# Grouped attention with V stationary and P in two float32r parts, its output projection and residual in the same stage

## The chip, the cores and the metric

One core of one Trainium2 chip runs the whole program. The metric is the device time of one execution in microseconds. Three runs of the kernel before took 4271.28, 4275.6 and 4275.38 us, with a median of 4275.38 us.

## What is computed

The program is a network of four layers over x of 4 x 1024 tokens and 256 features. Only the end of the last layer is touched by the change. Its attention is grouped and causal, and its result is projected, weighed by a gated layer and added to x:

```
xn     = layernorm(x3)
q,k,v  = rope(xn Wq), rope(xn Wk), xn Wv     8 query heads, 4 key/value heads, 128 wide
P      = softmax(causal(q k^T / sqrt(128)))  for each of 4 batches and 8 heads, 1024 x 1024
o      = concat_heads(P v)                   4 x 1024 x 1024
out    = x3 + g * (o Wo)                     Wo is 1024 x 256
g      = silu(gated(xn; Wg, Wu, Wd))         the gated layer, hidden size 768
```

## The kernel before

The program is a row of stages. Each stage has its own tiles and semaphores, and ends with all engines at a barrier, so no work of one stage overlaps that of another. The last layer has four of them: `n3` (normalization and the q, k, v products), `a3` (attention), `f3` (gated layer), `n4` (output projection and residual). Results pass between stages through HBM.

`a3` is `attention_stage` (L765). A unit is one key/value head of one batch with its two query heads; there are 16 units. A slot is one block of 128 queries of one head against the 1 to 8 key blocks that the causal mask leaves; there are 16 slots in a unit, in the order of blocks 0, 7, 1, 6, 2, 5, 3, 4. For a slot of nb key blocks the work is:

- scores (L883): q and k are each kept as a high and a low float32r part, and three products (`PAIRS`) are summed, for up to 512 keys at a time. A rest that is just 128 keys wide is done in plain float32 instead, which the trace shows as two records. The mask is added by a bfloat16 matmul (L886).
- the maximum (L994, DVE), exp with its row sum (L952, ACT);
- nb transposes of 128x128 (L899) into one of two PSUM banks `T`, and copies of each group of up to four blocks to `pT`, by ACT (L962) or DVE (L1003) in turn;
- P V (L909): P^T is stationary, V moves, plain float32, two records for a block, into one of two banks `O`;
- the division by the row sum (L1008, L1011, DVE) and a store of 64 KB to `o3`.

The order of the work is written out by hand: each engine runs scores of slot s+2, transposes of slot s+1 and values of slot s, each in one fixed order, and an engine runs strictly in its order.

`n4` is `update_stage` (L92). For each of 8 chunks of 512 tokens it loads o, x and g, transposes o (32 transposes, L211, copied by ACT at L243), multiplies by Wo in plain float32 (64 records, L218) and updates x on DVE (L267, L274).

Names of the trace: `a_` stands for a stage's own tiles (`a_SC` scores, `a_T` transposes, `a_pT` P^T, `a_O` P V), `n_` and `f_` likewise.

## Time and profile before

| what | value |
|---|---|
| median of 3 runs | 4275.38 us |
| the profiled execution | 4279.36 us |
| its span in the trace | 4277.6 us |
| PE busy over the span | 3378.9 us (79%) |
| DVE, ACT, POOL busy over the span | 2037.3, 1572.9, 568.5 us |
| granted TensorE clock, mean | 0.897 |
| `a3`, first DMA to the first DMA of `f3` | 3179.98 to 3868.24 us |
| `f3`, likewise to `n4` | 3868.24 to 4095.67 us |
| `n4`, to the end of the span | 4095.67 to 4277.6 us |

How to read it: a stage begins with its first DMA issue on SP's queue. PE's busy time is that of matmul records, whose ends are modelled and overlap, so rates are read from the distance between starts. A granted clock of 1.00 is 2.4 GHz, 0.50 is 1.2 GHz.

### The profile page before, as it was taken

How to read it: one execution, taken by the hardware profiler on the slowest of the kernel's cores; microseconds unless marked ns; L12 is line 12 of the kernel's file. 1: busy time of each engine (PE TensorE's matmuls, PEld its weight loads, DVE VectorE, ACT ScalarE, POOL GpSimd, SP SyncE). 2: the span in 40 equal slices, each digit the busy share in tenths (PEclk: the TensorE clock that was granted, in tenths of full speed). 3: DMA queues.
4: the chain of work that ended last, by engine and by line, in shares of the span. 5: the costliest groups of instructions: out<-in, count | busy, mean ns of one | idle time of the engine just before them, and what ended most of it. 6: DMA issues, size and time to landing. Idle time of an engine off the chain costs nothing. (4 is left out here: it accounts for less than half of the span.)

```text
span 4277.6 us, 66572 instructions
## 1 busy us (share of the span) xinstructions
PE 3378.9 (79%) x24040; PEld 2511.0 (59%) x24040; DVE 2037.3 (48%) x3232; ACT 1572.9 (37%) x3016; POOL 568.5 (13%) x342
## 2 busy tenths in 40 slices
PE   7998966588887555868888828947869999998978
PEld 6787855244343444734434325626768888887867
DVE  3333247566663640656767400026856666663201
ACT  4323322266565221316655602111114454443312
POOL 0111334100000000000000030023431111112200
PEclk9999988699998776969999958978989999999999
DMA  6212047755441124985445043347662222221055
GB/s 226 83 48 69 29 142 252 112 72 74 66 63 38 45 54 133 317 174 74 69 69 70 15 155 114 123 132 226 192 169 65 83 65 84 65 65 67 29 148 147
DMA packets 428046, 451.64 MB, mean 106 GB/s; under 512 B 99869, under 2 KB 352736, under 8 KB 425328
## 3 DMA queue, kind: packets, MB, share of 16 engines
q1 hardware_dynamic: 424752, 440.79, 40.0%
q0 software_dynamic: 3072, 7.83, 0.6%
q8 instruction: 147, 2.41, 0.3%
q14 instruction: 75, 0.61, 0.1%
HBM read 248.75 MB, written 190.89 MB: 103 GB/s over the span
## 5 line engine op out<-in xcount | busy, mean ns | idle before, releaser
L1455 DVE TENSOR_REDUCE a_pm<-a_SC 128x2 f32<-128x1024 f32 (+3 forms) x640 | 694.7, 1116 | 353.6 <-PE a_SC L1306 208.5
L1416 ACT ACTIVATE a_pT<-a_ST 128x512 f32<-128x512 f32 (+2 forms) x1280 | 642.2, 555 | 437.2 <-PE a_ST L1344 277.3
L1306 PE MATMUL a_SC<-a_ks,a_qs 64*128 64x512 f32 (+3 forms) x1536 | 344.2, 453 | 109.0 <-DMA a_maskTh<-in_maskTh 68.7
L909 PE MATMUL a_O<-a_v,a_pT 128*128 128x128 f32 (+1 forms) x2816 | 415.5, 295 | 0.0
L952 ACT ACTIVATE a_prob<-a_SC,a_nmax 128x1024 f32<-128x1024 f32 (+7 forms) x288 | 225.6, 783 | 495.9 <-DVE a_nmax L994 464.6
L1336 PE MATMUL a_ST<-a_qs,a_ks 64*128 64x512 f32 (+3 forms) x1536 | 318.7, 419 | 110.6 <-ACT a_pT L1416 97.0
L909 PEld LDWEIGHTS a_O<-a_v,a_pT 128*128 128x128 f32 x2816 | 373.4, 192 | 11.5
L883 PE MATMUL a_SC<-a_kp,a_qp 128*128 128x512 f32 (+2 forms) x1344 | 349.2, 392 | 29.1 <-DVE a_kp L1027 22.7
L1306 PEld LDWEIGHTS a_SC<-a_ks,a_qs 64*128 64x128 f32 x1536 | 156.2, 200 | 363.3 <-DVE a_pm L1455 176.5
L1358 PE MATMUL a_OT<-a_pT,a_vp 128*32 128x512 f32 (+3 forms) x3072 | 343.3, 520 | 27.1 <-ACT a_osb L1421 21.7
L994 DVE TENSOR_REDUCE a_nmax<-a_SC 128x1 f32<-128x1024 f32 (+7 forms) x288 | 232.3, 807 | 154.1 <-PE a_SC L886 81.1
L518 PE MATMUL n_R<-n_xs,n_w 128*128 128x512 f32 x1152 | 292.0, 409 | 8.5 <-DVE n_xs L637 8.5
L883 PEld LDWEIGHTS a_SC<-a_kp,a_qp 128*128 128x128 f32 x1344 | 234.9, 193 | 65.4 <-issue 32.9
L1336 PEld LDWEIGHTS a_ST<-a_qs,a_ks 64*128 64x128 f32 x1536 | 155.7, 192 | 192.2 <-ACT a_pT L1416 172.4
L518 PEld LDWEIGHTS n_R<-n_xs,n_w 128*128 128x128 f32 x1152 | 222.0, 197 | 55.4 <-DVE n_xs L637 10.3
L899 PE MATMUL a_T<-a_ident,a_prob 128*128 128x128 f32 x1408 | 205.4, 276 | 39.8 <-ACT a_prob L952 38.9
L1662 DVE TENSOR_TENSOR f_h<-f_U,f_sg 128x512 f32<-128x512 f32 x96 | 66.3, 691 | 270.4 <-ACT f_sg L1629 270.4
L750 POOL TENSOR_TENSOR n_fin<-n_tc,n_ts 128x1024 f32<-128x1024 f32 x64 | 164.9, 2583 | 213.6 <-DVE n_ts L649 204.8
L1041 POOL TENSOR_TENSOR a_qp<-a_q,a_qp 128x1024 fp32r<-128x1024 f32 (+1 forms) x33 | 84.8, 2571 | 764.6 <-ACT a_qp L946 764.6
L899 PEld LDWEIGHTS a_T<-a_ident,a_prob 128*128 128x128 f32 x1408 | 153.7, 141 | 51.1 <-ACT a_prob L952 42.4
L1590 PE MATMUL f_G<-f_x,f_wg 128*128 128x512 f32 x576 | 150.2, 397 | 40.6 <-DVEq L1683 37.5
L1696 POOL TENSOR_TENSOR f_h<-f_h 128x512 fp32r<-128x512 f32 x96 | 123.1, 1289 | 419.4 <-ACT f_h L1621 419.4
(221 smaller groups left out, 4957.1 us busy)
## 6 DMA issues: line engine op xcount, KB each, us to landing
a_qs<-q_parts SPq DMA_DIRECT2D x192, 128.0 KB, 7.1
a_ks<-k_parts SPq DMA_DIRECT2D x192, 128.0 KB, 7.6
n_g<-g SPq DMA_DIRECT2D x32, 512.0 KB, 6.6
r_w<-in_re_w SPq DMA_DIRECT2D x16, 1024.0 KB, 8.5
q<-n_fin SPq DMA_DIRECT2D x64, 256.0 KB, 3.4
a_q<-q SPq DMA_DIRECT2D x32, 512.0 KB, 4.2
o<-a_o SPq DMA_DIRECT2D x256, 64.0 KB, 1.5
n_o<-o SPq DMA_DIRECT2D x32, 512.0 KB, 8.0
```

What stands on the lines that cost most here:

```text
L518: last = pe.matmul(R[(n * PJ + j) % len(R)][:, x], wt[a][:, c, at:at + P], xs[b][:, n % 2, c, :], start=term == terms[0], stop=term == ter ...
L750: pool.tensor_tensor(fin[:, j % 2], tc[:, m % 2], ts[:, m % 2], ALU.add).then_inc(f_ready, 1)
L883: last = pe.matmul(SC[k][:, lo:hi], q[:, u, h, c, qb * P:(qb + 1) * P], key[:, u, c, lo:hi], start=term == terms[0], stop=term == terms[-1 ...
L899: last = pe.transpose(T[m % 2][:, b % 4 * P:(b % 4 + 1) * P], prob[:, k, b * P:(b + 1) * P], ident[:])
L909: last = pe.matmul(O[k][:], pT[:, k, b, :], vt[:, u, b, :], start=(b == 0), stop=(b == nb[s] - 1))
L952: act.activation(prob[:, k, 0:nb[s] * P], SC[k][:, 0:nb[s] * P], ACT.Exp, bias=nmax[:, k:k + 1], accum_out=rsum[:, s % 4:s % 4 + 1]).then_ ...
L994: dve.tensor_reduce(nmax[:, k:k + 1], SC[k][:, 0:nb[s] * P], AX, ALU.max, negate=True).then_inc(m_ready, 1)
L1306: last = pe.matmul(bank_of(q)[:, t, x * w:(x + 1) * w], qs[rows, u, s, qb * P:(qb + 1) * P], ks[rows, u, s, lo:hi], start=True, stop=not o ...
L1336: last = pe.matmul(ST[m % len(ST)][:, x * w:(x + 1) * w], ks[rows, u, ss[x], kb * P:(kb + 1) * P], qs[rows, u, ss[x], lo:lo + w], start=Tr ...
L1358: last = pe.matmul(OT[32 * j:32 * j + 32, lo - h * HALF:HALF], vp[:, u % 2, kb, j, :], pT[:, s % NBUF, j // RT, j % RT, 0:w], start=(kb == ...
L1416: act.activation(dst, src, ACT.Exp).then_inc(e_ready, 1)
L1455: dve.tensor_reduce(dst, src, AX, ALU.max).then_inc(sc_used, 1)
```

## The change

`update_stage` goes; `grouped_attention_stage` takes the place of `attention_stage` for the last layer, and the gated layer `f3` runs ahead of it, since its g is needed in the new stage. The tensor `o3` is gone. The other stages are the same.

In the new stage P V is turned round: V is stationary, kept as high and low float32r parts, and P^T moves, also in two parts, 256 queries (a pair of slots) at a time; so the result O is transposed already, with features on partitions, and needs no transposes ahead of the projection. ACT copies every group of transposes to the high part of `pT`, and DVE subtracts to get the low part. The last key block of a pair moves 128 columns. The inverse row sums are brought along the free axis by two transposes of a broadcast (L1037), copied by DVE to `rT`, and multiplied with O to `oT`. `oT` is cut in two (ACT `op[0]`, POOL `op[1]`), and six float32r matmuls of 256 columns (L1050) project it and sum both heads in one bank `SO`; DVE adds that to the running sum `acc`, and POOL makes x + g * acc after the last unit of a batch. Scores always use three float32r products, for a rest of 128 keys too. Slots of a unit now come as nb = 1, 2, 1, 2, 3, 4, 3, 4, 5, 6, 5, 6, 7, 8, 7, 8: for each pair k = 0 to 3 of query blocks head 0, then head 1. There is one bank pair-wide `O` and not two, `T` still has two banks. Each engine has one order of steps, written as below: at step r scores of slot r+6, the second or first half of P V of a pair, on odd steps the projection of the pair before, then transposes of slot r+5.

```diff
+def grouped_attention_stage(nc, name, consts, qT, kT, v, w_o, x_in, g_in, x_out, batches, groups):
...
+        H = 2
+        SU = H * QB
+        NS = groups * SU
+        W2 = 2 * P
+        raw = st.sb("raw", [P, R, S])
...
+        pT = [st.sb(f"pT{x}", [P, 2, QB, W2], F32R) for x in range(2)]
...
+        xo = st.sb("xo", [P, 2, 2, D])
+        SC = [st.ps(f"SC{k}", (P, S)) for k in range(2)]
+        T = [st.ps(f"T{k}") for k in range(2)]
+        O = st.ps("O", (P, 2, W2))
...
+        def where(s):
+            u, r = divmod(s, SU)
+            k, r = divmod(r, 4)
+            return u, k, r // 2, r % 2
+        nb = [2 * where(s)[1] + where(s)[3] + 1 for s in range(NS)]
+        ng = [(b + 3) // 4 for b in nb]
+        SC_AT, T_AT, LEAD_IN, CUT_AT = 6, 5, 6, SU + 3
...
+            def scores(i, s):
...
+                w = nb[s] * P
+                for lo in range(0, w, 512):
+                    hi = min(w, lo + 512)
+                    for x, y in PAIRS:
+                        last = pe.matmul(SC[k][:, lo:hi], qp[x][:, u % 2, h, qb * P:(qb + 1) * P], kp[y][:, u % 2, lo:hi],
+                                         start=(x, y) == PAIRS[0], stop=(x, y) == PAIRS[-1] and hi < w)
+                    if hi == w:
+                        last = pe.matmul(SC[k][:, w - P:w], identb[:], mask[:], start=False, stop=True)
+                last.then_inc(s_ready, 1)
+            def transposes(i, s):
+                n, k = i * NS + s, s % 2
+                pe.wait_ge(p_ready, n + 1 + 2)
+                for g in range(ng[s]):
+                    m = gbase[s] + g
+                    pe.wait_ge(pt_lo, i * G + m + 1)
+                    for b in range(g * 4, min(nb[s], g * 4 + 4)):
+                        last = pe.transpose(T[m % 2][:, b % 4 * P:(b % 4 + 1) * P], prob[:, k, b * P:(b + 1) * P], ident[:])
+                    last.then_inc(t_ready, 1)
+
+            def attend(i, p, half):
+                u, pair, h, _ = where(2 * p)
+                n = i * NP + p
+                if half == 0:
+                    if p % (SU // 2) == 0:
+                        pe.wait_ge(lo_ready, i * (groups * R) + (u + 1) * R)
+                    pe.wait_ge(o_used, n + 1)
+                kbs = 2 * pair + 2
+                for b in range(kbs)[half * kbs // 2:(half + 1) * kbs // 2]:
+                    if b == half * kbs // 2 or b == 4:
+                        pe.wait_ge(pt_lo, i * G + gbase[2 * p + 1] + b // 4 + 1 + 2)
+                    a = 1 if b == kbs - 1 else 0
+                    for x, y in PAIRS:
+                        pe.matmul(O[:, 0, a * P:W2], vp[x][:, u % 2, b, :], pT[y][:, p % 2, b, a * P:W2],
+                                  start=b == 0 and (x, y) == PAIRS[0], stop=b == kbs - 1 and (x, y) == PAIRS[-1])
+                if half == 1:
+                    pe.wait_ge(r_ready, n + 1)
+                    for a in range(2):
+                        last = pe.transpose(O[:, 1, a * P:(a + 1) * P], rinv[:, p % 2, a:a + 1].broadcast_to([P, P]), ident[:])
+                    last.then_inc(o_ready, 1)
+
+            def project(i, p):
+                u, _, h, _ = where(2 * p)
+                n = i * NP + p
+                if p == 0:
+                    pe.wait_ge(wo_lo, 1)
+                pe.wait_ge(op_lo, n + 1 + 2)
+                if h == 0:
+                    pe.wait_ge(so_used, i * NQ_ + p // 2 + 1)
+                for a in range(2):
+                    for x, y in PAIRS:
+                        last = pe.matmul(SO[:, a, :], op[x][:, p % 2, a * P:(a + 1) * P], wop[y][:, u * H + h, :],
...
+            def step(i, r, more):
+                at(scores, i, r + SC_AT, NS, more)
+                if r % 2 == 1:
+                    at(attend, i, (r + 3) // 2, NP, more, 0)
+                else:
+                    at(attend, i, (r + 2) // 2, NP, more, 1)
+                if r % 2 == 1:
+                    at(project, i, (r - 1) // 2, NP, more)
+                at(transposes, i, r + T_AT, NS, more)
...
+            def exps(i, s):
+                n, k = i * NS + s, s % 2
+                act.wait_ge(m_ready, n + 1)
+                act.wait_ge(t_ready, i * G + (gbase[s - 1] + 2 if s else 0))
+                act.activation(prob[:, k, 0:nb[s] * P], SC[k][:, 0:nb[s] * P], ACT.Exp, bias=nmax[:, k:k + 1],
+                               accum_out=rsum[:, s % 4:s % 4 + 1]).then_inc(p_ready, 1)
+
+            def turned(i, s):
+                p, a = divmod(s, 2)
+                act.wait_ge(o_ready, i * NP + p + 1)
+                for g in range(ng[s]):
+                    m = gbase[s] + g
+                    lo, hi = g * 4, min(nb[s], g * 4 + 4)
+                    act.wait_ge(t_ready, i * G + m + 1 + 2)
+                    act.copy(pT[0][:, p % 2, lo:hi, a * P:(a + 1) * P],
+                             T[m % 2][:, 0:(hi - lo) * P].rearrange("p (b q) -> p b q", q=P)).then_inc(pt_hi, 1)
+
+            def outputs(i, p):
+                n = i * NP + p
+                act.wait_ge(o_used, n + 1 + 1)
+                act.wait_ge(projected, n + 1)
+                act.copy(op[0][:, p % 2], oT[:, p % 2]).then_inc(op_hi, 1)
...
+            def step(i, r, more):
+                at(exps, i, r + SC_AT, NS, more)
+                if r % 2 == 0:
+                    at(outputs, i, (r + 2) // 2, NP, more)
+                at(turned, i, r + T_AT, NS, more)
+                at(cuts, i, r + CUT_AT, NS, more)
...
+            def maxima(i, s):
+                n, k = i * NS + s, s % 2
+                dve.wait_ge(s_ready, n + 1)
+                dve.tensor_reduce(nmax[:, k:k + 1], SC[k][:, 0:nb[s] * P], AX, ALU.max, negate=True).then_inc(m_ready, 1)
+
+            def inverses(i, p):
+                dve.wait_ge(p_ready, i * NS + 2 * p + 2 + 2)
+                dve.reciprocal(rinv[:, p % 2, :], rsum[:, 2 * p % 4:2 * p % 4 + 2]).then_inc(r_ready, 1)
+            def turned(i, s):
+                p, a = divmod(s, 2)
+                for g in range(ng[s]):
+                    m = gbase[s] + g
+                    lo, hi = g * 4, min(nb[s], g * 4 + 4)
+                    dve.wait_ge(pt_hi, i * G + m + 1)
+                    cols = (slice(None), p % 2, slice(lo, hi), slice(a * P, (a + 1) * P))
+                    dve.tensor_tensor(pT[1][cols], T[m % 2][:, 0:(hi - lo) * P].rearrange("p (b q) -> p b q", q=P), pT[0][cols],
+                                      ALU.subtract).then_inc(pt_lo, 1)
+
+            def normalise(i, p):
+                n = i * NP + p
+                dve.wait_ge(o_ready, n + 1 + 2)
+                dve.wait_ge(op_lo, n + 1)
+                dve.wait_ge(o_used, n + 1)
+                dve.tensor_copy(rT[:], O[:, 1]).then_inc(rt_copied, 1)
+                dve.wait_ge(rt_copied, n + 1)
+                dve.tensor_tensor(oT[:, p % 2], O[:, 0], rT[:], ALU.mult).then_inc(o_used, 1)
+
+            def total(i, q):
+                n = i * NQ_ + q
+                u, k = divmod(q, QB // 2)
+                tile = acc[:, 2 * k:2 * k + 2, :]
+                if u == 0:
+                    dve.wait_ge(updated, i * (QB // 2) + k + 1)
+                    last = dve.tensor_copy(tile, SO[:])
+                else:
+                    dve.wait_ge(so_used, n + 1 - QB // 2 + 1)
+                    last = dve.tensor_tensor(tile, SO[:], tile, ALU.add)
+                last.then_inc(so_used, 1)
...
+            def step(i, r, more):
+                at(maxima, i, r + SC_AT, NS, more)
+                if r % 2 == 1:
+                    at(inverses, i, (r + 3) // 2, NP, more)
+                else:
+                    at(normalise, i, (r + 2) // 2, NP, more)
+                at(turned, i, r + T_AT, NS, more)
+                if r % 4 == 3:
+                    at(total, i, (r - 3) // 4, NQ_, more)
...
+            def outputs(i, p):
+                pool.wait_ge(op_hi, i * NP + p + 1)
+                pool.tensor_tensor(op[1][:, p % 2], oT[:, p % 2], op[0][:, p % 2], ALU.subtract).then_inc(op_lo, 1)
...
+            def update(i, q):
+                    pool.wait_ge(xg_in, i * 32 + 32)
+                pool.wait_ge(so_used, i * NQ_ + q + 1 + 1)
+                pool.tensor_tensor(prod[:], acc[:, tile, :], gt[:, tile, :], ALU.mult).then_inc(pool_self, 1)
+                pool.wait_ge(xo_stored[k % 2], i * (16 * (QB // 4)) + k // 2 * 16)
+                pool.wait_ge(pool_self, n + 1)
+                pool.tensor_tensor(xo[:, k % 2], prod[:], xt[:, tile, :], ALU.add).then_inc(updated, 1)
...
-    v3, o3 = scratch("v3", (B, NK, S, P)), scratch("o3", (B, NQ, S, P))
+    v3 = scratch("v3", (B, NK, S, P))
...
     enter_stage(nc, "n3", a, tiles(x2), a["w3"], NQ // 2, NK // 2, NK * P, float(np.float32(1.0 / np.sqrt(128.0))), qk3, head_major(v3),
                 x_out=tiles(x3), xnT=xnT, o_in=token_major(on), w_o=a["wo2"], g_in=tiles(g), tables=(a["cos128"], a["sin128"]))
-    attention_stage(nc, "a3", a, q3.rearrange("(u h) p s -> u h p s", h=NQ // NK), k3, v3.rearrange("b k s n -> (b k) s n"),
-                    o3.rearrange("b (k h) s n -> (b k) h s n", h=NQ // NK), B * NK, NQ // NK, 1, P, True)
     swiglu_stage(nc, "f3", xnT, a["wg3"], a["wu3"], a["wd3"], tiles(g))
-    update_stage(nc, "n4", a, tiles(x3), x_out=tiles(out.rearrange("b s d -> (b s) d")), o_in=head_major(o3), w_o=a["wo3"],
-                 o_chunks=NQ, g_in=tiles(g))
-
+    by_batch = [ap.rearrange("(b s) d -> b s d", b=B) for ap in (x3, g)]
+    grouped_attention_stage(nc, "a3", a, q3.rearrange("(u h) p s -> u h p s", h=NQ // NK), k3, v3.rearrange("b k s n -> (b k) s n"),
+                            a["wo3"], *by_batch, out, B, NK)
 def shape_constants():
```

The order of instructions as built. First TensorE before, a stretch in `a3` (`a_SC` scores, `a_T` transposes, `a_O` P V):

```order
L883 MATMUL a_SC<-a_kp,a_qp 128x512 x6
L886 MATMUL a_SC<-a_mask,a_identb 128x128
L899 MATMUL a_T<-a_ident,a_prob 128x128
L909 MATMUL a_O<-a_v,a_pT 128x128 x5
L883 MATMUL a_SC<-a_kp,a_qp 128x256 x3
L886 MATMUL a_SC<-a_mask,a_identb 128x128
L899 MATMUL a_T<-a_ident,a_prob 128x128 x8
```

And TensorE after, one pair of slots of the new stage (`a_SO` projection; L1037 spreads the inverse sums):

```order
L1032 MATMUL a_O<-a_pT,a_vp 128x256 x9
L1050 MATMUL a_SO<-a_wo,a_op 128x256 x6
L1016 MATMUL a_T<-a_ident,a_prob 128x128 x5
L1003 MATMUL a_SC<-a_kp,a_qp 128x512 x3
L1003 MATMUL a_SC<-a_kp,a_qp 128x384 x3
L1006 MATMUL a_SC<-a_mask,a_identb 128x128
L1032 MATMUL a_O<-a_pT,a_vp 128x256 x6
L1032 MATMUL a_O<-a_pT,a_vp 128x128 x3
L1037 MATMUL a_O<-a_ident,a_rinv 128x128 x2
L1016 MATMUL a_T<-a_ident,a_prob 128x128 x6
L1003 MATMUL a_SC<-a_kp,a_qp 128x512 x6
L1006 MATMUL a_SC<-a_mask,a_identb 128x128
```

Before, a slot's P V follows the transposes of the next slot. Now the second half of a pair's P V, its inverse sums, the transposes of the next pair's second slot and one slot's scores come in this order, and the next pair's P V behind them.

ACT after, near the end of a unit in the new stage (`a_op` is the high part of the normalized O):

```order
L1084 ACTIVATE a_prob,a_rsum<-a_SC,a_nmax 128x896
L1101 CAST a_op<-a_oT 128x256
L1094 CAST a_pT<-a_T 128x4x128
L1094 CAST a_pT<-a_T 128x2x128
L1084 ACTIVATE a_prob,a_rsum<-a_SC,a_nmax 128x1024
L1094 CAST a_pT<-a_T 128x4x128
L1094 CAST a_pT<-a_T 128x3x128
L1084 ACTIVATE a_prob,a_rsum<-a_SC,a_nmax 128x896
L1101 CAST a_op<-a_oT 128x256
L1094 CAST a_pT<-a_T 128x4x128 x2
```

On ACT nothing of O stood in the row before. Now the cast of the normalized O of a pair stands ahead of the copies of the next pair's second slot.

DVE after, the same stretch:

```order
L1131 TENSOR_REDUCE a_nmax<-a_SC 128x1
L1152 COPY a_rT<-a_O 128x256
L1154 TENSOR_TENSOR a_oT<-a_O,a_rT 128x256
L1144 TENSOR_TENSOR a_pT<-a_T,a_pT 128x4x128
L1144 TENSOR_TENSOR a_pT<-a_T,a_pT 128x2x128
L1131 TENSOR_REDUCE a_nmax<-a_SC 128x1
L1135 RECIPROCAL a_rinv<-a_rsum 128x2
L1144 TENSOR_TENSOR a_pT<-a_T,a_pT 128x4x128
L1144 TENSOR_TENSOR a_pT<-a_T,a_pT 128x3x128
L1166 TENSOR_TENSOR a_acc<-a_SO,a_acc 128x512
```

On DVE the low parts of `pT` stand behind the two instructions that normalize O on one step, and behind the next maximum on the other.

## Rows read from the trace of the kernel before

**Rows 1.** windows: stretch, length, busy PE, PEld, DVE, ACT, POOL; granted clock; DMA share, GB/s
```profile
3250.00:3260.00 10.00, 7.89 (x50) 7.00 (x49) 3.90 (x9) 2.66 (x7) 0.00 (x0) 0.83 0.29 87
3300.00:3868.00 568.00, 528.48 (x4096) 477.86 (x4094) 351.79 (x821) 276.52 (x636) 91.92 (x39) 1.00 0.23 70
4118.00:4278.00 160.00, 143.25 (x740) 121.21 (x739) 20.87 (x24) 31.15 (x58) 0.00 (x0) 0.99 0.55 150
1400.00:1700.00 300.00, 166.56 (x768) 136.93 (x768) 123.49 (x229) 70.21 (x209) 0.00 (x0) 0.73 0.27 72
```

**Rows 2.** timeline (start, length, engine, line, operation, count): borders of `a3`, `f3`, `n4`
```profile
3179.98 0.35 SPq L833 DMA_DIRECT2D a_ident<-in_ident  x1
...
3194.82 0.77 PE L883 MATMUL a_SC<-a_k,a_q 128*128 128x128 f32 x2 [26.65 <-DVE a_kp L1027]
...
3868.24 0.40 SPq L1558 DMA_DIRECT2D f_xT<-xnT  x1
...
4095.67 0.36 SPq L159 DMA_DIRECT2D n_ident<-in_ident  x1
...
4272.25 1.22 DVE L274 TENSOR_TENSOR n_xnew<-n_x,n_tmp 128x1024 f32<-128x1024 f32 x1
```

**Rows 3.** the branch that ACT passes once in each unit of `a3`
```profile
L943 ACTq FUSED_REGOPS  x14: 37/37/37, 3218.2 to 3761.2; - x14
```

**Rows 4.** timeline of `a3`, TensorE records: scores, mask, transposes, P V
```profile
3449.15 1.63 PE L883 MATMUL a_SC<-a_kp,a_qp 128*128 128x512 f32 x6
...
3450.63 0.23 PE L886 MATMUL a_SC<-a_mask,a_identb 128*128 128x128 bf16 x1
...
3456.24 1.95 PE L909 MATMUL a_O<-a_v,a_pT 128*128 128x128 f32 x16
...
3457.95 0.77 PE L883 MATMUL a_SC<-a_kp,a_qp 128*128 128x384 f32 x3
...
3458.56 0.23 PE L886 MATMUL a_SC<-a_mask,a_identb 128*128 128x128 bf16 x1
...
3458.63 0.93 PE L899 MATMUL a_T<-a_ident,a_prob 128*128 128x128 f32 x7
...
3459.40 0.61 PE L909 MATMUL a_O<-a_v,a_pT 128*128 128x128 f32 x4
```

**Rows 5.** timeline of `f3`: the down products, float32r, 256 columns
```profile
4073.57 17.53 PE L1604 MATMUL f_D<-f_wd,f_h 128*128 128x256 f32 x144 [0.40 <-PE f_U L1590]
```

**Rows 6.** `a3` by form, 3400 to 3460 us: count, busy us, mean ns, idle before
```profile
L1003 DVE COPY a_pT<-a_T 128x512 f32<-128x512 f32 x9 | 6.2, 685 | 2.9 <-PE a_T L899 2.9
...
L962 ACT COPY a_pT<-a_T 128x512 f32<-128x512 f32 x8 | 4.6, 581 | 0.7 <-PE a_T L899 0.6
...
L994 DVE TENSOR_REDUCE a_nmax<-a_SC 128x1 f32<-128x1024 f32 x3 | 3.7, 1225 | 2.4 <-PE a_SC L886 2.4
L952 ACT ACTIVATE a_prob<-a_SC,a_nmax 128x1024 f32<-128x1024 f32 x3 | 3.3, 1114 | 7.3 <-DVE a_nmax L994 7.3
...
L1003 DVE COPY a_pT<-a_T 128x256 f32<-128x256 f32 x3 | 1.2, 415 | 0.0
L952 ACT ACTIVATE a_prob<-a_SC,a_nmax 128x128 f32<-128x128 f32 x3 | 1.1, 367 | 2.7 <-PE a_T L899 2.7
L962 ACT COPY a_pT<-a_T 128x256 f32<-128x256 f32 x3 | 1.1, 366 | 0.0
...
L994 DVE TENSOR_REDUCE a_nmax<-a_SC 128x1 f32<-128x128 f32 x3 | 0.8, 281 | 0.0
```

**Rows 7.** instructions by form in `f3`: ACT's cast and DVE's product of 512 columns
```profile
L1662 DVE TENSOR_TENSOR f_h<-f_U,f_sg 128x512 f32<-128x512 f32 x48 | 33.1, 691 | 134.9 <-ACT f_sg L1629 134.9
L1621 ACT CAST f_h<-f_h 128x512 fp32r<-128x512 f32 x48 | 29.5, 614 | 2.0 <-DVE f_h L1662 2.0
```

**Rows 8.** timeline of `a3`: a maximum and the exp that waits for it
```profile
3440.95 0.96 DVE L994 TENSOR_REDUCE a_nmax<-a_SC 128x1 f32<-128x768 f32 x1 [0.46 <-PE a_SC L886]
...
3442.03 0.90 ACT L952 ACTIVATE a_prob<-a_SC,a_nmax 128x768 f32<-128x768 f32 x1 [1.58 <-DVE a_nmax L994]
```

383 lines of the change are left out of this document (190 added, 193 removed).

## The prediction

> **What bounds the kernel now.** I read the borders of the stages first, then the windows of each stage, then single slots in the timeline. The reader should see that the change reaches two stages only. `a3` takes 3868.24 − 3179.98 = 688.3 us, and `n4` takes 4277.6 − 4095.67 = 181.9 us [rows 2]; together 870.2 us. `f3`, 227.4 us, is only moved ahead, with the same input and the same instructions, and I cost that at nothing: barriers part the stages, so nothing covers it and nothing can be lost. In `a3` TensorE is busy 528 of 568 us at a granted clock of 1.00, in `n4` 143 of 160 us, while DVE is busy 62% and ACT 49% of `a3` [rows 1]. So both stages are TensorE's. A unit of `a3` takes (3761.2 − 3218.2) / 13 = 41.8 us [rows 3]. The question for the new stage is whether TensorE still sets its pace.
>
> **TensorE's work.** Prices are distances between starts. Scores of three blocks take 0.61 us to the mask, of eight blocks 1.48, so about 0.17 for each block more; mask and switch to transposes take 0.07; seven transposes take 0.77, or 0.11 each; sixteen plain P V records take 1.71, or 0.107 each [rows 4]. A float32r product of 256 columns takes 17.53 / 144 = 0.12 us [rows 5].
> Float32r with 128 moving columns does not occur by itself before. Below, it can cost a quarter of a 512-column product, 0.054 us; above, no more than such a product whole, 0.216 (1.48 us less the switch, by six) [rows 4]. I take 0.11, since transposes and plain records of the same width, each with its own weight load, all come every 0.11.
> For a head (nb = 1 to 8), before: scores 7.5 us, transposes 36 x 0.11 = 4.0, P V 72 x 0.107 = 7.7: 19.2. After: scores 7.8 (three products of 128 for the rests of nb = 1 and 5), transposes 4.0, P V 16 x 3 x 0.12 + 4 x 3 x 0.11 = 7.1, inverse sums 8 x 0.11 = 0.9, projection 24 x 0.12 = 2.9: 22.7. Before, two heads were 38.4 us of work in a unit of 41.8, so waits add 9%. If TensorE set the pace again, the new stage would need 16 x 45.4 x 1.09 = 792 us and its ends.
>
> **The round that replaces it.** I think it doesn't set the pace, because of the order on ACT and DVE. Behind the second half of a pair's P V stand, one after another: DVE copies the inverse sums (256 columns), DVE multiplies, ACT casts `op`, ACT copies the first group of the next pair's second slot, DVE subtracts to get its low part. Only then may TensorE begin the next pair's P V; and that pair's second half starts the same again. TensorE has just the transposes and scores of one slot each to lay over it.
> The chain, from the last issued matmul: end of the record 0.16 (a transpose is shown 0.16 longer than its distance, 0.93 against 0.77 for seven [rows 4]), hop 0.06, copy 0.41, hop 0.04, product 0.42, hop 0.07, cast 0.30, ACT copy 0.58, hop 0.04, subtraction 0.69, hop 0.08: 2.85 us. The copy of 256 columns is 415 ns and the ACT copy of 512 is 581 [rows 6]; the subtraction is priced as DVE's product of 512 columns with one operand in PSUM, 691 [rows 7], and at 256 columns as the copy; the cast is ACT's 614 for 512 [rows 7] less 256 columns at (1114 − 367) / 896 ns [rows 6], less 0.1 that overlaps the next instruction. The hop from DVE to ACT is 0.12 at its longest [rows 8]. Where the next second slot has two blocks, copy and subtraction are of 256 columns: 2.37 us.
> The rest of the round is TensorE's, in its order: P V of the pair, projection 0.72, transposes and scores (with the mask) of a first slot of 2k+1 blocks, inverse sums 0.22:
> k = 0: 0.69 + 0.72 + 0.11 + 0.53 + 0.22 = 2.27, with the chain 4.64.
> k = 1: 1.41 + 0.72 + 0.33 + 0.67 + 0.22 = 3.35, with the chain 6.20.
> k = 2: 2.13 + 0.72 + 0.55 + 1.17 + 0.22 = 4.79, with the chain 7.64.
> k = 3: 2.85 + 0.72 + 0.77 + 1.37 + 0.22 = 5.93, with the chain 8.78.
> Sum 27.3 for a head, 54.5 for a unit. TensorE's whole work is 45.4 of it; the other half of transposes and scores lies under the chain.
> DVE has its own way from one subtraction to the next copy of the inverse sums: second group, maximum of the second slot, exp and copy on ACT, two subtractions, every second pair the running sum, maximum of a first slot. With eight blocks: 0.61 + 1.33 + 1.11 + 0.62 + 1.09 + 0.61 + 1.01 = 6.4, against TensorE's 5.9. The pairs where that is longer add 0.3 to 0.6 us each, 2.0 in a unit by the same sum over the eight pairs. So 56.5 x 16 = 904 us.
>
> **Ends and clock.** From `a3`'s first DMA to its first matmul 14.8 us pass [rows 2]. The new stage needs only q, k and constants for it but queues 5 MB; I take 14, between 10 and 20. Its end has cast, low part, projection, sum, two POOL products of 1.3 us and a store, 9 us, of which the last pair's missing scores give 4 back. In sum 19 us.
> In `a3` the clock fell only in single windows, as 0.83 over 10 us where TensorE had waited [rows 1]; in the new stage TensorE works 80% of the time, and two thirds in pairs of one and two blocks. I charge one such dip for each unit, 1 us of the path, 16 in all; between 0 and 50.
> Sum: 904 + 19 + 16 = 939 us for 870.2, +69 us. The profiled execution took 4279.36 us, 1.8 more than its span and 4.0 above the median; the difference is put on the median: 4275.4 + 69 = 4344 us.
> **Costed at nothing:** the 256 stores of 64 KB to `o3` and its loads, which go away (the DMA share of `a3` is 0.23 [rows 1]); the x and g loads of a whole batch on SP behind four stores, which have three units' time; ACT's cuts of about 1 us, which stand in small slots after the copy and ahead of an exp that waits for DVE anyway; POOL's cuts and low parts of `op`, used three steps later. If that cover went, each cut would cost its 1 us, 64 in all.
>
> **The rule on banks.** The row shows P V of the next slot beginning at once behind transposes, with two `O` banks [rows 4]. The new stage has one. The Trainium skill (Perfetto Trace Analysis, Matmuls) says that independent groups of matmuls should rotate through PSUM banks, so that emptying one overlaps filling the next, which speaks against this change. By the bank alone I get little: DVE has emptied it 1.2 us after the last matmul, and TensorE has 0.73 us or more of other work, so under 1 us a unit: 792 + 19 + 16 = 827 us for the stage, 43 less than before, 4232 us. The order of ACT and DVE costs more than the bank.
>
> **Rivals.**
> A, TensorE sets the pace, faster. Its place is the next pair's P V: if the low part is there when transposes and scores end (chain below 0.7 to 2.4 us), the stage is 792 + 19 = 811 us, −59, so 4216 us. For it speaks that TensorE has the largest sum, 45.4 us a unit against 36 for DVE and 33 for ACT. Against it speaks the fixed order. The Trainium skill (Perfetto Trace Analysis, Identifying the Most-Contended Engine) takes the busiest engine as the one to look at, and by that it is this rival. Chance 0.12.
> B, the clock. A stage with TensorE busy 56% was granted 0.73 [rows 1]. At 0.90 the 16 x 32.7 = 523 us of matmuls on the path grow by 52: 4275 + 53 + 52 = 4380 us. Chance 0.10.
> C, float32r of 128 columns does not run as hoped: 18 such products a head lie on the path. At 0.216 they add 18 x 32 x 0.106 = 61 us: 4405 us. Chance 0.08. At 0.054 they would give 32 back, which is the range's.
> D, the chain is partly shorter and the two cancel, 4275 us. Chance 0.04.
>
> **The numbers.** The forecast has 0.66. Its range goes down by 32 (128 columns), 13 (0.1 us of hops in 128 rounds) and 16 (no dip) to about 4283, and up by the clock's and C's bounds to 4392. A difference of 0.2% (9 us) is about what a measurement of this kernel can tell. Faster: A and half of D, 0.14. Within: half of D and the forecast's low tail, 0.05. Slower: 0.81.
>
> **What would show it.** Right: the new stage takes about 939 us; TensorE waits for the low part of `pT` (L1144) ahead of P V (L1032), some 1 to 1.6 us for each of 128 pairs; ACT waits for `oT` ahead of L1101; a unit takes 55 to 58 us; DVE is at about 65%. Wrong: no wait ahead of L1032 and a unit of 50 us or less is A; a clock below 0.95 in the steady part is B; L1032 of 128 columns every 0.2 us is C.

## The result, and the profile after

| what | before | after |
|---|---|---|
| median | 4274.33 us (4 runs, 4271.28 to 4275.6) | 4353.4 us (4 runs, 4348.01 to 4353.74) |
| span of the profiled execution | 4277.6 us | 4351.6 us |
| mean granted TensorE clock | 0.897 | 0.897 |
| DMA | 451.64 MB | 418.83 MB |

The ratio is 1.0182, with a 95% interval from 1.0168 to 1.0197: 79 us slower. The forecast was +69 us.

The borders of the stages, in the timeline, as [rows 2] give them for before (start, length, engine, line, operation, count):

```profile
3169.78 0.38 SPq L1738 DMA_DIRECT2D f_xT<-xnT  x1
...
3398.27 0.36 SPq L952 DMA_DIRECT2D a_raw<-q  x1
```

The new stage takes 4351.6 − 3398.27 = 953.3 us where `a3` and `n4` took 870.2 [rows 2]: +83.1. `f3`, moved, takes 3398.27 − 3169.78 = 228.5 us after 227.4. It starts 3868.24 − 3169.78 = 698.5 us earlier than before; of that 688.3 is `a3`, which no longer stands ahead of it, and 10.2 us is gained in stages that the change doesn't touch. Profiled executions differ by more than that there: in the runs of this document in which `f3` stands ahead, its first DMA comes anywhere from 3163.81 to 3187.06 us. The whole comes to +74 in the spans.

The cast of `k` that ACT passes once in a unit, counted over the stage (count, duration, first and last start), answers to the branch of [rows 3]:

```profile
L1078 ACT CAST a_kp<-a_raw x15: 1048/1050/1051, 3422.8 to 4233.5; 128x1024 fp32r<-128x1024 f32 x15
```

A unit takes (4233.5 − 3422.8) / 14 = 57.9 us. The forecast had 56.5 and 1.0 for the clock.

The waits, from 3399 to 4351 us (engine and instruction, what it waited for, us in total, times, longest):

```profile
DVE a_pT L1144 <- ACT a_pT L1094: 363.3, 256, 3.4
ACT a_prob L1084 <- DVE a_nmax L1131: 340.4, 238, 3.5
PE a_O L1032 <- DVE a_pT L1144: 164.0, 128, 2.4
...
ACT a_op L1101 <- DVE a_oT L1154: 43.0, 55, 6.8
...
DVE a_rT L1152 <- PE a_O L1037: 22.5, 55, 1.7
```

TensorE waits ahead of the first P V of each of the 128 pairs, 164.0 / 128 = 1.28 us, and behind the stage's first unit nowhere else for long. One such wait with the chain in front of it, in the timeline:

```profile
3867.69 0.40 PE L1037 MATMUL a_O<-a_ident,a_rinv 128*128 128x128 f32 x2
...
3867.93 1.04 PE L1016 MATMUL a_T<-a_ident,a_prob 128*128 128x128 f32 x8
...
3868.13 0.42 DVE L1152 COPY a_rT<-a_O 128x256 f32<-128x256 f32 x1 [0.35 <-PE a_O L1037]
...
3868.59 0.43 DVE L1154 TENSOR_TENSOR a_oT<-a_O,a_rT 128x256 f32<-128x256 f32 x1
...
3869.05 0.41 ACT L1101 CAST a_op<-a_oT 128x256 fp32r<-128x256 f32 x1 [0.70 <-DVE a_oT L1154]
...
3869.36 1.07 ACT L1094 CAST a_pT<-a_T 128x512 fp32r<-128x512 f32 x2
...
3869.97 1.29 DVE L1144 TENSOR_TENSOR a_pT<-a_T,a_pT 128x512 fp32r<-128x512 f32 x2 [0.96 <-ACT a_pT L1094]
...
3870.72 1.70 PE L1032 MATMUL a_O<-a_pT,a_vp 128*128 128x256 f32 x12 [1.33 <-DVE a_pT L1144]
```

The reader should follow the starts: the copy of the inverse sums at 3868.13, the product, the cast of `op` that ACT makes first, then ACT's copy of a `T` bank that has long been full, then DVE's low part, then P V at 3870.72. That is 2.59 us, where the forecast's terms from the copy on add to 2.63. Nothing in the data joins the first half of that chain to the second; ACT's order does.

Not every round closes like this one. In the chain of work that ended last, followed back through the whole stage, DVE's low part releases P V 111 times; past the other pairs it runs on DVE and ACT. In 65 of the 111 the copy of the inverse sums that leads to it started right behind TensorE's matmuls, as here. In 13 DVE came to that copy late, from a maximum, and in 33 the chain ran through a maximum and an exp to ACT's copy. In these 46 the order of DVE and ACT held TensorE up by its other way round, from one subtraction through maximum and exp to the next. Both ways end in ACT's copy and the low part. The last two wait lines say the same: DVE waits for the inverse sums in 55 of 128 pairs, ACT for `oT` in 55.

The windows (stretch, length, busy PE, PEld, DVE, ACT, POOL, then granted clock and DMA share, GB/s), the steady part first, then around the border between two units:

```profile
3450.00:4250.00 800.00, 653.79 (x4750) 594.08 (x4749) 453.40 (x938) 412.06 (x938) 239.26 (x189) 0.97 0.15 47
3880.00:3885.00 5.00, 2.65 (x18) 1.95 (x16) 2.46 (x8) 3.19 (x9) 3.06 (x2) 1.00 0.02 5
3885.00:3890.00 5.00, 3.28 (x14) 2.98 (x15) 1.72 (x5) 1.08 (x3) 4.43 (x3) 0.67 0.03 8
3890.00:3895.00 5.00, 3.84 (x27) 3.25 (x27) 2.02 (x5) 2.50 (x6) 1.14 (x2) 0.98 0.65 182
```

TensorE is busy 82% of the time, at 0.97. Where the pairs of one and two blocks follow each other it was busy 2.65 of 5 us, then the granted clock fell: in windows of 1 us it is 0.50 from 3887 to 3890, that is 1.2 GHz. (This dip also has the border of the loop over batches ahead of it, where TensorE stood 2.77 us; most dips have not.) Of the 800 windows of 1 us between 3450 and 4250, 50 have a granted clock under 0.75, that is nearer 1.2 than 2.4 GHz. They are called low below. They lie in 14 separate dips: one for each unit, as forecast. `a3` went at 1.00 in 568 us [rows 1].

### The profile page after: what moved, and what is told of

It is laid out like the page before. It is cut to its first block and busy times, and to the rows that moved or that the text cites. A ratio compares the mean times of both kernels' runs of the same rounds, so it can differ in the third digit from the quotient of the medians.

```text
span 4351.6 us, 66210 instructions
## 1 busy us (share of the span) xinstructions
PE 3358.8 (77%) x23976; PEld 2505.7 (58%) x23976; DVE 2132.3 (49%) x3337; ACT 1690.5 (39%) x3289; POOL 741.6 (17%) x518
## 2 busy tenths in 40 slices
DMA packets 357826, 418.83 MB, mean 96 GB/s; under 512 B 95246, under 2 KB 282449, under 8 KB 355041
## 5 line engine op out<-in xcount | busy, mean ns | idle before, releaser
L1032 PE MATMUL a_O<-a_pT,a_vp 128*128 128x256 f32 (+1 forms) x1920 | 289.4, 293 | 164.0 <-DVE a_pT L1144 164.0
L1516 PE MATMUL a_ST<-a_qs,a_ks 64*128 64x512 f32 (+3 forms) x1536 | 318.1, 418 | 111.0 <-ACT a_pT L1596 97.2
L1144 DVE TENSOR_TENSOR a_pT<-a_T,a_pT 128x512 fp32r<-128x512 f32 (+3 forms) x384 | 202.2, 555 | 363.3 <-ACT a_pT L1094 363.3
L1032 PEld LDWEIGHTS a_O<-a_pT,a_vp 128*128 128x128 f32 x1920 | 249.8, 194 | 180.8 <-DVE a_pT L1144 132.6
L1084 ACT ACTIVATE a_prob<-a_SC,a_nmax 128x128 f32<-128x128 f32 (+7 forms) x256 | 190.1, 743 | 340.4 <-DVE a_nmax L1131 340.4
L1003 PE MATMUL a_SC<-a_kp,a_qp 128*128 128x512 f32 (+3 forms) x1152 | 284.0, 375 | 17.1 <-DVE a_kp L1172 12.0
L1003 PEld LDWEIGHTS a_SC<-a_kp,a_qp 128*128 128x128 f32 x1152 | 198.3, 200 | 38.8 <-DVE a_kp L1172 12.2
L1463 POOL COPY a_vp<-a_vin 128x512 f32<-128x512 f32 x32 | 19.7, 616 | 1063.3 <-PE a_OT L1538 999.8
L1131 DVE TENSOR_REDUCE a_nmax<-a_SC 128x1 f32<-128x128 f32 (+7 forms) x256 | 191.7, 749 | 12.6 <-PE a_SC L1006 12.5
L1094 ACT CAST a_pT<-a_T 128x512 fp32r<-128x512 f32 (+3 forms) x384 | 170.7, 480 | 68.4 <-PE a_T L1016 68.1
```

What stands on the lines that cost most here:

```text
L1003: last = pe.matmul(SC[k][:, lo:hi], qp[x][:, u % 2, h, qb * P:(qb + 1) * P], kp[y][:, u % 2, lo:hi], start=(x, y) == PAIRS[0], stop=(x, y) ...
L1032: pe.matmul(O[:, 0, a * P:W2], vp[x][:, u % 2, b, :], pT[y][:, p % 2, b, a * P:W2], start=b == 0 and (x, y) == PAIRS[0], stop=b == kbs - 1 ...
L1084: act.activation(prob[:, k, 0:nb[s] * P], SC[k][:, 0:nb[s] * P], ACT.Exp, bias=nmax[:, k:k + 1], accum_out=rsum[:, s % 4:s % 4 + 1]).then_ ...
L1094: act.copy(pT[0][:, p % 2, lo:hi, a * P:(a + 1) * P], T[m % 2][:, 0:(hi - lo) * P].rearrange("p (b q) -> p b q", q=P)).then_inc(pt_hi, 1)
L1131: dve.tensor_reduce(nmax[:, k:k + 1], SC[k][:, 0:nb[s] * P], AX, ALU.max, negate=True).then_inc(m_ready, 1)
L1144: dve.tensor_tensor(pT[1][cols], T[m % 2][:, 0:(hi - lo) * P].rearrange("p (b q) -> p b q", q=P), pT[0][cols], ALU.subtract).then_inc(pt_l ...
```

## The experiments

The theory: what costs is the order on ACT and DVE, which puts the output of one pair into the chain of the next pair's P V. Rivals: TensorE's own work sets the pace, or the single bank `O` does. Distances from the changed kernel are differences of two ratios times 4274 us. A microsecond at 1.2 GHz costs at most half a microsecond, so the low windows, scaled from 800 us to the whole stage, tell about how much of a distance can at most be the clock's. Line numbers move by some lines in edited kernels.

### One slot further ahead

```
-        SC_AT, T_AT, LEAD_IN, CUT_AT = 6, 5, 6, SU + 3
+        SC_AT, T_AT, LEAD_IN, CUT_AT = 7, 6, 7, SU + 3
```

with eight places for the sums of exp (`rsum`) where there were four. Transposes, copies and low parts of a slot then stand a slot ahead of their use.

> Scores and transposes (with maxima, exp, copies and low parts) run one slot further ahead of P V; the row sums get eight places so that this is free of races. Theory (the order of ACT and DVE puts cast, copy and subtraction of the next pair's last slot between two pairs' P V): that chain leaves the round, the wait of P V for the low part of P^T falls from 164 us to under 30 us, TensorE sets the pace with 45 us of work a unit plus the 9% of waits the old stage had; the new stage falls from 953 to about 825 us, the kernel from 4353 to about 4228 us, faster than the kernel before. Rival 1 (the single bank for O is what parts the pairs): nothing changes, 4353 us. Rival 2 (TensorE's own work already fills the stage): nothing changes either.

Measured: 4259.73 us (8 runs), ratio 0.9968 [0.9952, 0.9984]: 91 us less than the changed kernel, and less than the kernel before. The waits, 3450 to 4250 us:

```profile
PE a_O L1032 <- DVE a_oT L1154: 69.9, 88, 2.0
PE a_SC L1003 <- issue: 5.0, 2, 2.7
PE a_T L1016 <- DVE a_pT L1144: 1.1, 7, 0.2
```

No wait for the low part ahead of P V is left; what is left is for the bank `O`. The theory stands, its size was 32 us too hopeful: that remaining wait is 70 of 800 us. The clock rose with it, from 50 low windows to 13, which is at most 23 of the 91 us.

### ACT's copy ahead of its cast of `op`

```
+                at(turned, i, r + T_AT, NS, more)
                 if r % 2 == 0:
                     at(outputs, i, (r + 2) // 2, NP, more)
-                at(turned, i, r + T_AT, NS, more)
```

> On ACT alone the copies of the next slot's transposes stand ahead of the cast of the normalized O. Theory: the chain between two pairs becomes transposes, copy, subtraction, some 2.05 us instead of 2.85 (1.35 instead of 2.37 with two blocks), where TensorE's transposes and scores do not fill it anyway (2.4 us with eight blocks): 6 us a unit less, 97 us in all, 4256 us. Rival 1 (single bank): no change, 4353. Rival 2 (TensorE's work): no change.

Measured: 4274.97 us (10 runs), ratio 1.0013 [0.9999, 1.0027]: 72 us less than the changed kernel. Two statements in another order give back nine tenths of the loss; the forecast was 97. The clock has at most 14 of the 72, with 29 low windows for 50. The wait ahead of P V fell from 141.1 us in the steady 800 to 86.9:

```profile
PE a_O L1032 <- DVE a_pT L1144: 86.9, 108, 1.9
```

### A longer cast in the chain

```
-        op = [st.sb(f"op{x}", [P, 2, W2], F32R) for x in range(2)]
+        opw = st.sb("opw", [P, 2, 2, W2], F32R)
+        op = [opw[:, :, 0], st.sb("op1", [P, 2, W2], F32R)]
...
-                act.copy(op[0][:, p % 2], oT[:, p % 2]).then_inc(op_hi, 1)
+                act.copy(opw[:, p % 2], oT[:, p % 2:p % 2 + 1, :].broadcast_to([P, 2, W2])).then_inc(op_hi, 1)
```

> The cast of the normalized O to its high part writes 512 columns instead of 256 (the same values twice), so it takes 0.21 us longer. Theory: it lies on the path of each of the 128 pairs, 128 x 0.21 = 27 us slower than the changed kernel, 4380 us. Rivals 1 and 2: ACT is idle half of the time, no change, 4353 us.

Measured: 4392.59 us (4 runs), ratio 1.0285 [1.0256, 1.0314]: +44 us, of which 128 times 0.21 explains 27. The clock went the right way for the rest, 0.95 in the steady part after 0.97, with 73 low windows for 50, at most 16 us; no run parts the two.

### The gated layer ahead, alone

```
+    swiglu_stage(nc, "f3", xnT, a["wg3"], a["wu3"], a["wd3"], tiles(g))
     attention_stage(nc, "a3", a, q3.rearrange("(u h) p s -> u h p s", h=NQ // NK), k3, v3.rearrange("b k s n -> (b k) s n"),
...
-    swiglu_stage(nc, "f3", xnT, a["wg3"], a["wu3"], a["wd3"], tiles(g))
```

> The kernel before with the gated layer run ahead of its old attention stage and nothing else. Theory: the move costs and gives nothing, 4274 us within 0.2%. Rival: the move itself is worth some us, as the stages ahead of it ended 10 us earlier in the profile of the changed kernel than before: 4264 us.

Measured: 4272.08 us (10 runs), ratio 0.9996 [0.9979, 1.0014]. The move costs nothing.

### Less work for TensorE, under the chain and outside it

```
-                    for x, y in PAIRS:
+                    used = PAIRS[:1] if s % 2 == 1 else PAIRS
+                    for x, y in used:
...
-                                         start=(x, y) == PAIRS[0], stop=(x, y) == PAIRS[-1] and hi < w)
+                                         start=(x, y) == used[0], stop=(x, y) == used[-1] and hi < w)
```

and the same with `s % 2 == 0`. It leaves out the products with the low parts of q and k. The scores of odd slots lie under the chain, those of even slots don't.

> In every second slot (those of 2, 4, 6 and 8 key blocks) the scores are one float32r product instead of three; the low parts of q and k are left out there. It takes 4.3 us of TensorE's work from each unit, 70 us in all. Theory: these scores lie under the chain of DVE and ACT, so 0 to 10 us less than the changed kernel, 4343 to 4353 us, and the wait of P V for the low part of P^T grows from 164 to about 230 us. Rival 2 (TensorE's work sets the pace): 70 us less, 4283 us.

> The same in the other slots (1, 3, 5 and 7 key blocks), 63 us of TensorE's work in all. Theory: these scores are on the path, but DVE's own way from one subtraction to the next normalization is close behind, so about half shows: 32 us less, 4321 us, and DVE's waits for P V ahead of the copy of the inverse sums nearly vanish. Rival 2: 63 us less, 4290 us.

Measured: odd slots 4404.01 us, ratio 1.0311 [1.0288, 1.0334], **55 us slower** with less work; even slots 4330.86 us, ratio 1.0137 [1.0114, 1.016], 19 us faster. That odd slots' work isn't on the path was right, since no time came back; that leaving it out costs 55 us was in neither theory. For the even slots 32 us had been forecast. The wait for the low part, odd slots left out and then even slots left out, where it was 141.1 us in the changed kernel:

```profile
PE a_O L1033 <- DVE a_pT L1145: 184.4, 103, 2.9
```

```profile
PE a_O L1033 <- DVE a_pT L1145: 181.5, 114, 2.8
```

So in even slots too much of the work taken away came back as a longer wait. DVE's wait for the inverse sums nearly vanished, as forecast (7.0 us for 18.2 in the steady 800): once they come sooner, DVE is held up by its own way. The windows of the kernel with less work in odd slots:

```profile
3450.00:4250.00 800.00, 610.59 (x4146) 559.61 (x4144) 426.64 (x880) 386.71 (x879) 225.70 (x179) 0.89 0.14 47
3915.00:3920.00 5.00, 2.47 (x15) 1.83 (x15) 2.45 (x5) 2.08 (x4) 3.46 (x2) 0.92 0.03 10
3920.00:3925.00 5.00, 3.20 (x15) 3.20 (x16) 1.38 (x4) 1.69 (x5) 2.08 (x3) 0.50 0.46 126
```

The granted clock is 0.89 after 0.97: 179 low windows, in 48 dips, after 50 and 14. The work left out made each wait longer (184.4 / 103 = 1.79 us), and the clock fell behind such stretches. The low windows bound the clock's part at 83 us, so it can be all of the 55; the next experiment tests that.

### Filler in the waits

```
+            def fill(i, s):
+                u, pair, h, a = where(s)
+                if s % 4 == 1:
+                    for c in range(2 * nb[s]):
+                        pe.matmul(SO[:, 0, 0:P], qp[0][:, u % 2, h, s % 2 * P:(s % 2 + 1) * P], kp[0][:, u % 2, 0:P], start=False, stop=False)
...
                 at(scores, i, r + SC_AT, NS, more)
+                if r > 0:
+                    at(fill, i, r + SC_AT, NS, more)
```

in the kernel with one score product in odd slots; and, with `range(8)`, in the changed kernel. The filler is added into `SO`, so in both kernels the output is not the reference's; it is for timing only.

> The kernel with one of three score products in odd slots, and beside it filler: in every second wait for the low part of pT (behind the odd slot's scores, where TensorE alone holds the bank SO) as many products of 128 columns, accumulated into SO, as two slots have lost (2, 4, 6 or 4 times 2 up to 16, 0.22 to 1.76 us). The sums in SO are not the reference's. Theory (the granted clock answers to TensorE's idle time, and that is why leaving 70 us of work out made the kernel slower): the filler lies in waits of 1.8 us and costs nothing by itself, TensorE is busy as in the changed kernel again (about 650 of the 800 us from 3450 to 4250), the granted clock there goes from 0.89 back to about 0.97, and the time from 4404 to 4340 to 4355 us. Rival (the shorter scores disturb the order of ACT and DVE, and the clock is only a companion): the order is not touched by the filler, so the time stays at 4400 us or grows. Rival (every product issued costs its time, whatever waits): 4404 + 63 = 4467 us.

> The changed kernel with eight filler products of 128 columns (0.88 us) in every second of the 128 waits for the low part of pT, which are 1.3 us on average; all real work stays. The sums in SO are not the reference's. Theory (the waits lower the clock from 1.00 to 0.97 in the steady part, at TensorE's own work of some 620 us of 926): filler of 56 us in waits brings the clock to 0.99 or 1.00 and the time down by 5 to 20 us, to 4328 to 4343 us, less up to 5 us where the filler is longer than a short wait. Rival (the clock does not answer to filler): no change, 4348 us, or up to 15 us more.

Measured, odd slots and filler: 4361.95 us (5 runs), ratio 1.0211 [1.019, 1.0233]: 43 us **less** than without the filler. Its windows:

```profile
3450.00:4250.00 800.00, 651.96 (x4913) 603.04 (x4912) 449.11 (x927) 406.43 (x926) 233.15 (x186) 0.96 0.15 47
```

Adding matmuls that the computation has no use for gave back 43 of 55 us, with the order on ACT and DVE untouched; 72 windows are low, in 19 dips, after 179 in 48. Both rivals fall. The forecast of 4340 to 4355 is missed by 7 us, and the clock by 0.01.

Measured, changed kernel and filler: 4356.08 us (5 runs), ratio 1.0187 [1.0166, 1.0207], as the changed kernel. Waits fell from 141.1 to 97.2 us, but 13 dips are left of 14 and the clock stays at 0.97. The 4328 to 4343 us of my theory are missed, and the rival has the time right. So that part of the theory fell: filler in every second wait doesn't remove the one dip at a unit's border. Whether more filler at just that place would, wasn't tried.

### Both orders turned

```
                     at(inverses, i, (r + 3) // 2, NP, more)
-                else:
+                at(turned, i, r + T_AT, NS, more)
+                if r % 2 == 0:
                     at(normalise, i, (r + 2) // 2, NP, more)
-                at(turned, i, r + T_AT, NS, more)
```

on DVE, with ACT's order as in the second experiment.

> Copies ahead of the cast on ACT, and on DVE the low parts ahead of the two instructions that normalize O. Theory: the low parts are there early, but the single bank of O is now emptied only behind them; the chain is 3.5 us with eight blocks (2.85 now), 2.1 with two (2.37 now): 26 us slower than the changed kernel, 4380 us, and P V now waits for the product that empties O and not for the low part. Rival 1 (the bank is what parts the pairs now): about 1.3 us more for each of 128 pairs, 4520 us.

Measured: 4467.61 us, ratio 1.0451 [1.0434, 1.0469]: +115 us. TensorE's wait is where the theory put it, on the bank:

```profile
PE a_O L1032 <- DVE a_oT L1154: 171.8, 97, 2.6
```

The size was too small by 88 us. The clock, 0.92 with 136 low windows, is part of that, at most 61 of the 115 us; how large a part no run separates.

### What is left with one slot ahead

In the kernel one slot ahead DVE comes late to the bank `O`. Three orders of DVE's step were tried on it. First the normalise ahead of the maximum:

```
+                if r % 2 == 0:
+                    at(normalise, i, (r + 2) // 2, NP, more)
                 at(maxima, i, r + SC_AT, NS, more)
...
-                else:
-                    at(normalise, i, (r + 2) // 2, NP, more)
```

> The kernel with scores and transposes one slot further ahead, and in even steps DVE's normalise (L1152, L1154) ahead of its maximum (L1131). In one_ahead TensorE waited 65 of 800 us for DVE to empty the single bank O, and the timeline showed a maximum of 1.1 to 1.2 us between the inverse sums and the copy. Theory (order on DVE is what is left): the waits for oT ahead of P V fall to under 25 us in the same stretch, and of 83 waits most go; the exp comes 0.85 us later, for which ACT's next work has 1 to 2 us of room: 4259 to 4225 to 4240 us. Rival (the maximum that comes later holds back the exp, its transposes and the scores behind them): the wait moves to the transposes (for prob) and the time stays at 4255 to 4275 us.

Measured: 4337.04 us (5 runs), ratio 1.0154 [1.0133, 1.0175], 79 us worse than one slot ahead alone:

```profile
PE a_T L1016 <- DVE a_pT L1144: 75.8, 70, 1.6
PE a_O L1032 <- DVE a_oT L1154: 35.3, 66, 1.0
```

The wait for `O` halves, short of the 25 us forecast, but the transposes now wait 75.8 us for their bank `T`, which the low part frees (3.4 for `prob`): as I read it, because the later maximum makes exp, copy and low part later. The 4225 to 4240 us of the theory are missed by some 100. The rival was right about the kind, a wait that moves to the transposes, though it named `prob`, and its time was too low. The clock was 0.99 as with one slot ahead alone, so it has no part in this loss.

Then the running sum a step later, behind the low parts, and last between normalise and low parts:

```
-                if r % 4 == 3:
-                    at(total, i, (r - 3) // 4, NQ_, more)
+                if r % 4 == 0 and r > 0:
+                    at(total, i, (r - 4) // 4, NQ_, more)
+                elif r == NS - 1:
+                    at(total, i, NQ_ - 1, NQ_, more)
```

and, for the last:

```
+                if r % 4 == 0 and r > 0:
+                    at(total, i, (r - 4) // 4, NQ_, more)
                 at(turned, i, r + T_AT, NS, more)
-                if r % 4 == 3:
-                    at(total, i, (r - 3) // 4, NQ_, more)
+                if r == NS - 1:
+                    at(total, i, NQ_ - 1, NQ_, more)
```

> The kernel one slot further ahead, with DVE's running sum (L1163, L1166: 0.68 us, every second pair) one step later: behind the even step's normalise and low parts, where it stood ahead of the maximum and the normalise. Theory (in one_ahead TensorE waits 65 to 70 us of 800 in 83 to 88 places for DVE to empty the bank O, because DVE comes to it late: its copy L1152 itself waits only 9 us): every second normalise comes 0.68 us earlier, so up to 0.68 x 64 = 43 us, and as only part of the waits is that long, 10 to 30 of it: 4230 to 4250 us, waits for oT at 35 to 55 us. Rival (DVE is late by the low parts, which wait for ACT's copies; the sum only fills such a wait): no change, 4259 us within 5. Rival (the sum now delays the next maximum as much): 4260 to 4275 us.

> As sum_later, but DVE's running sum stands between the even step's normalise and its low parts. In sum_later the waits for oT fell from 70 to 34 us of 800, and new ones of 65 us in 56 places came ahead of the projection (L1050), for the sum that frees the single bank SO. Theory (SO's wait came from the low parts ahead of the sum, which take up to 1.3 us and wait for ACT themselves): the sum now follows the normalise at once, the waits ahead of L1050 fall to under 15 us, those for oT stay at 34, and the time is 4225 to 4250 us. Rival (low parts that come 0.68 us later hold back the transposes, which need their bank T, or P V): the wait moves to L1016 or L1032 for pT, 4255 to 4285 us.

Measured: behind the low parts 4295.1 us (6 runs), ratio 1.005 [1.0033, 1.0067]. Its waits:

```profile
PE a_SO L1050 <- DVE a_acc L1166: 48.2, 41, 1.4
PE a_O L1032 <- DVE a_oT L1154: 34.3, 58, 1.2
PE a_SO L1050 <- DVE a_acc L1163: 16.5, 15, 1.4
```

The wait for `O` fell as expected, and a new one came for the other single bank, `SO`, which none of the three expectations had named; it was slower than all of them. Between normalise and low parts: **4231.88 us** (6 runs), ratio 0.9918 [0.99, 0.9936], 36 us faster than before and 113 faster than the changed kernel. Its waits from 3450 to 4250 us:

```profile
PE a_O L1032 <- DVE a_oT L1154: 39.9, 63, 1.4
...
PE a_SO L1050 <- DVE a_acc L1166: 1.7, 1, 1.7
```

and its cast of `k` in each unit:

```profile
L1078 ACT CAST a_kp<-a_raw x15: 1054/1057/1061, 3415.2 to 4120.5; 128x1024 fp32r<-128x1024 f32 x15
```

The wait for `SO` is gone, that for `O` stays, as forecast, and so is the time. A unit takes (4120.5 − 3415.2) / 14 = 50.4 us, at a clock of 0.99, near rival A's 792 / 16 = 49.5. So the new stage can beat the two old ones; the order of its steps decides.

## Why the prediction was right

- **Whose pace.** Right: not TensorE's work but the order on ACT and DVE. Shown by the first two experiments, which leave TensorE's work as it was and give back 91 and 72 us.
- **The chain.** 2.63 us forecast from the copy on, 2.59 in the timeline; 1.28 us of wait for each of 128 pairs, 1 to 1.6 forecast. ACT waited for `oT` ahead of L1101, but only in 55 of 128 pairs.
- **The round.** 56.5 + 1.0 us a unit forecast, 57.9 measured; all units together 926 us for 920. The round that the forecast adds up, through TensorE's P V and inverse sums, is the one that closes in 65 of 111 places; in 46 DVE comes late, by its own way.
- **Ends.** 953.3 − 926.6 = 26.7 us against 19, the term that was mis-sized. The first matmul came at 3405.66, 7.4 us after the first DMA, earlier than the 14 forecast, but the first P V only at 3413.30, after a trip through scores, maximum, exp and transposes, 15.0 us in all. The last inverse sums start at 4340.98, 10.6 us ahead of the end, where 9 was forecast. The 4 us that were to be given back don't show. Both ends went at a low clock, 0.57 from 4337 to 4341 us, and the ten microseconds behind the first P V, which the rounds were priced for at full clock, at 1.2 GHz:

```profile
3413.00:3423.00 10.00, 7.52 (x28) 6.23 (x28) 3.44 (x11) 5.69 (x13) 7.54 (x3) 0.50 0.90 300
```

- **Clock.** One dip a unit, as forecast. At 1.2 GHz a record takes twice its time at 2.4, so 50 of 800 us, or 60 in a stage of 953, cost at most 30 us, against a term of 16; what lay under waits cost nothing. What I hadn't seen is how steep it is: the same order with 70 us less work has 48 dips.
- **DVE.** Forecast at about 65%, measured 453.40 / 800 = 57%. Its sum of 36 us a unit is 32.8 in the trace. Its own way was priced at 2.0 us a unit, as longer by 0.3 to 0.6 us in a few pairs. The trace has it, or ACT's exp behind it, in 46 of 111 closings, so it matters in more pairs than forecast; what it costs beyond TensorE's way no run measures.
- **Costed at nothing.** Right for the move of `f3`. The DMA savings (32.8 MB) brought nothing that shows in the time. ACT's cuts cost nothing like the 64 us bound: the unit leaves no room for it.
- **The bank.** In the changed kernel TensorE never waited for `O`; with the order mended it is all that it waits for, 40 to 70 of 800 us. The rule on banks (the Trainium skill, Perfetto Trace Analysis, Matmuls), to rotate independent groups through different banks, bears on the mended kernel. There TensorE waits 69.9 us of 800 for the one bank to be emptied, which agrees with it; no run gives that kernel a second bank.
- **Rival A.** It fell as the forecast of this kernel. The Trainium skill (Perfetto Trace Analysis, Identifying the Most-Contended Engine) calls the engine with the highest occupancy the most contended one, to be optimized first, and judges TensorE by the share of its peak rate and by its weight loads rather than by its matmul busy time. TensorE was highest, 82% in matmuls and 594.08 / 800 = 74% in weight loads, against 57% for DVE. This case doesn't agree: taking 70 us of work from it under the chain made the kernel 55 us slower, taking 63 us elsewhere gave 19, and a reordering on ACT gave 72. Once the order was mended a unit took 50.4 us, near what TensorE's own work was priced at; no run took work from it there.
- **Rivals B, C and D.** The clock stayed at 0.97, not 0.90. D fell with the measured waits, which are as long as forecast. Float32r products of 128 columns come about 0.12 us apart in the timeline (three take 3879.60 − 3879.23 = 0.37):

```profile
3879.23 0.53 PE L1032 MATMUL a_O<-a_pT,a_vp 128*128 128x128 f32 x3
3879.60 0.40 PE L1037 MATMUL a_O<-a_ident,a_rinv 128*128 128x128 f32 x2
```

- **Slips in the sums.** None of these moved the forecast. B's 523 us at a clock of 0.90 grow by 523 / 0.9 − 523 = 58 us and not 52. C's upper price of 0.216 us doesn't follow from its rows: 1.48 us less the switch of 0.07, by six, is 0.235, and C would be 72 us and not 61. The upper end of the range, 4392 us, is neither of the bounds it names: the clock's 50 us gives 4378, C's price 4405.

## What to carry to other kernels

When a step is fused into a stage whose order is written by hand, write down for each engine what now stands in front of the operation that the pacing engine waits for: one cast of 0.4 us ahead of a copy cost 72 us here, what it did to the clock included, and a reordering is a two-line experiment. After each mend look at the next wait on a single buffer, and place the instruction that frees it at once behind what it needs. Don't judge an edit by TensorE's busy time alone: work taken away under a wait can cost time.

## What the runs showed of the hardware

TensorE's granted clock answers to how idle the engine is, also at some 80% of busy time in the mean. With 653.79 of 800 us busy it was 0.97; with 610.59, 0.89; with filler that brought the busy time back to 651.96, 0.96, and the time went down by 43 us although more was issued. Mean busy time doesn't decide it: the kernel with less work in even slots was busy 613.80 us, about the same, and kept 0.97 (12 dips), while the changed kernel with more filler, 697.88 us busy, had 0.97 as well. So it matters where the idle time lies:

```profile
3450.00:4250.00 800.00, 613.80 (x4548) 554.00 (x4549) 463.49 (x966) 419.95 (x963) 242.84 (x194) 0.97 0.14 47
```

```profile
3450.00:4250.00 800.00, 697.88 (x5181) 639.86 (x5182) 454.24 (x939) 412.18 (x939) 238.01 (x190) 0.97 0.15 48
```

The two dips shown above (from 3887 us in the changed kernel, around 3920 in that with less work in odd slots) stand behind slots of one and two blocks, where waits and small tiles follow each other, and behind the border of the loop over batches, where TensorE stood another 2.8 and 2.5 us; in the changed kernel that border comes twice in the 800 us, the dips 14 times. The 48 dips of the kernel with less work in odd slots come three or four to a unit, behind larger slots too: its longest wait in the 800 us was 2.9 us, so the clock fell without TensorE ever standing longer than that at one time. How much idle time in how long a stretch it takes wasn't measured.
